# Audio tower with a mixture of experts: two groups of TensorE transposes moved next to other transposes

## What was changed

The transposes of inner values (`transpose_hidden`) move from between the two up projections, and the transposes of gathered rows (`transpose_rows`) move from behind the second, into the second up projection: both stand behind its eight hi products and ahead of its four lo products. In a token tile the transpose of the next tile's patches moves from behind the product with `tail` to directly behind the transposes of inner values. The number of instructions of work is the same.

```diff
--- before.py
+++ after.py
@@ -1203,6 +1203,8 @@
                         pe.wait_ge(T["t_s1"], a + 1)
                     transpose_channels(bank[2], act).then_inc(T["t_htps"], 1)
                 if attend:
+                    if more:
+                        transpose_patches(a + 1)
                     if not ffn:
                         pe.wait_ge(w_F, HEADS)
                     pe.wait_ge(T["t_ysb"], a + 1)
@@ -1212,8 +1214,6 @@
                     if not ffn:
                         pe.wait_ge(s_tail, 16 * len(TAIL_ROWS))
                     MM(bank[4][:], y0[:], tail[:], start=False, stop=True).then_inc(T["t_h2ps"], 1)
-                    if more:
-                        transpose_patches(a + 1)
                 if ffn:
                     pe.wait_ge(T["t_htsb"], f + 1)
                     down_products(bank[6], hT_hl, lambda k, m: sw2_hl[m][:, k, :],
@@ -1267,10 +1267,12 @@
                 o = place * PLACE + k * 2 * BLK + offset
                 return [ring[:, bass.ds(o + m * BLK, n)] for m in range(2)]
 
-            def up(j, place, offset, dst, done):
+            def up(j, place, offset, dst, done, before_lo=lambda: None):
+                def lo_ready():
+                    pe.wait_ge(R["e_xlo"], j + 1)
+                    before_lo()
                 products(dst[:, 0:HID], [([xgT_hl[:, n, k, :] for n in range(2)], weights(place, k, offset, HID))
-                                         for k in range(KT)],
-                         lambda: pe.wait_ge(R["e_xlo"], j + 1)).then_inc(done, 1)
+                                         for k in range(KT)], lo_ready).then_inc(done, 1)
 
             def transpose_hidden(j):
                 pe.wait_ge(R["e_act"], j + 1)
@@ -1295,12 +1297,13 @@
                 pe.wait_ge(R["e_xsb"], j + 1)
                 if before:
                     pe.wait_ge(R["e_act"], j)
+                def transposes():
+                    if before:
+                        transpose_hidden(j - 1)
+                    if after:
+                        transpose_rows(t + c, 1 - c)
                 up(j, place, 0, bank[1], R["e_h1ps"])
-                if before:
-                    transpose_hidden(j - 1)
-                up(j, place, HID, bank[2], R["e_h3ps"])
-                if after:
-                    transpose_rows(t + c, 1 - c)
+                up(j, place, HID, bank[2], R["e_h3ps"], transposes)
                 if before:
                     down(j - 1, place_of(j - 1))
```

## What the kernel has to compute

```python
# L0_tok: 63 windows of 128 samples (stride 64) of each of 64 sequences, times W (512 x 128), plus b
h = patches @ W.T + b                                        # (64, 63, 512)

# L0_attn on layernorm(h), 3 heads, each of width 512
scores = einsum('hbnd,hbmd->hbnm', Q, K) / sqrt(512)
attn = einsum('hbnm,hbmd->hbnd', softmax(scores, axis=2), V)
h = h + mean(attn, axis=0) @ fc_w.T + fc_b

# L0_ffn on layernorm(h): shared expert and top 2 of 8 experts, hidden width 448
scores = softmax(xf @ gate_w); _, sel = top_k(scores + expert_bias, 2)
routed_in = xf[token_idx] * top_scores_sorted[:, None]       # tokens sorted by expert
g = silu(ragged_dot(routed_in, w1, counts)) * ragged_dot(routed_in, w3, counts)
routed_out = ragged_dot(g, w2, counts)
out = (silu(xf @ sw1) * (xf @ sw3)) @ sw2
out = out.at[token_idx].add(routed_out)
return h + out
```

## Where the time went without the edit

| | |
|---|---|
| runs, median (lowest to highest) | 1221.49 us (1217.22 to 1223.75) |
| profiled execution, its own time / its span | 1221.6 / 1219.9 us |
| mean granted clock of TensorE | 0.972 |
| TensorE matmuls busy, share of the span | 1147.4 us (94%) |
| TensorE weight loads | 986.3 us (81%) |
| VectorE / ScalarE / GpSimd | 47% / 31% / 32% |
| TensorE in the chain that ended last | 84% (DMA 8%, VectorE 4%) |
| TensorE busy, 700 to 1190 us (routed tiles) | 468.42 of 490.00 us |
| TensorE idle at line 1262 until gathered rows had landed | 19.4 us in 8 waits and 9.2 us in 2 waits |
| the same, from 640 us on | 8.7 us in 3 waits |

### One profiled run, no edit

How to read it: one execution, slowest core, us unless ns; L and a number is a source line. 1 busy time by engine, 2 the same in 40 slices (tenths; PEclk the granted TensorE clock), 3 DMA queues, 4 the chain that set the end, 5 groups by cost and what they waited for, 6 DMA issues and landing times.

```text
span 1219.9 us, 22494 instructions
## 1 busy us (share of the span) xinstructions
PE 1147.4 (94%) x6538; PEld 986.3 (81%) x6539; DVE 576.9 (47%) x1453; ACT 373.8 (31%) x940; POOL 392.9 (32%) x533
## 2 busy tenths in 40 slices
PE   8999999999999999975799999999889999999865
PEld 7868888888888888855688888888778888888754
DVE  0356666666666666679333333333223333333312
ACT  2234444444444444424221221221111221221201
POOL 1132322223333232323243343343233443343321
PEclk9999999999999999997899999999989999999978
DMA  9315555555555555549883333334943333333782
GB/s 339 138 62 199 188 194 192 195 183 181 181 181 181 194 196 195 189 171 347 253 244 60 69 60 61 69 61 90 354 90 66 69 58 62 69 60 60 218 246 27
DMA packets 51975, 184.59 MB, mean 151 GB/s; under 512 B 6900, under 2 KB 11508, under 8 KB 44150
## 3 DMA queue, kind: packets, MB, share of 16 engines
q1 hardware_dynamic: 36086, 147.13, 35.0%
q0 software_dynamic: 15872, 37.24, 16.7%
HBM read 102.52 MB, written 81.79 MB: 151 GB/s over the span
## 4 chain that ended last, share of the span: by engine, by line
PE 84%; DMA 8%; DVE 4%; issue 2%; SPq 1%; POOL 1%; ACT 0%; DVEq 0%; POOLq 0%; ACTq 0%
PE bank L1098 16%; PE bank L1099 15%; PE bank L1102 15%; PE bank L1116 11%; PE bank L1120 5%; DMA ring<-expert_parts 3%; PE bank L1108 3%; PE bank L1065 3%; DMA rows_out<-acc,s_idx 3%; PE bank L1262 2%; PE bank L1151 2%; PE bank L1121 2%; PE bank L1117 2%; PE bank L1196 2%; DMA h<-xn_rows,g_idx 2%; PE bank L1145 2%
## 5 line engine op out<-in xcount | busy, mean ns | idle before, releaser
L1098 PE MATMUL bank<-ring,xnT_hl 128*128 x560 | 213.2, 381 | 14.3 <-DMA ring<-expert_parts 11.9
L1099 PE MATMUL bank<-ring,xnT_hl 128*128 x560 | 205.2, 366 | 0.0
L539 POOL DMA_INDIRECT rows_out<-acc,s_idx x70 | 112.3, 1604 | 215.8 <-DVE acc L1005 215.8
L474 POOL TENSOR_TENSOR blk_hl<-cutting,blk_hl 128x1408 fp32r<-128x1408 f32 x32 | 103.0, 3218 | 208.5 <-ACT blk_hl L634 208.5
L692 ACT ACTIVATE hT_hl<-bank 128x512 fp32r<-128x512 f32 x70 | 42.0, 600 | 360.8 <-PE bank L1109 360.8
L1102 PE MATMUL bank<-ring,xnT_hl 128*128 x560 | 136.6, 366 | 0.0
L1014 DVE TENSOR_TENSOR hT_hl<-bank,hT_hl 128x512 fp32r<-128x512 f32 x70 | 48.4, 691 | 182.2 <-ACT hT_hl L692 182.2
L1098 PEld LDWEIGHTS bank<-ring,xnT_hl 128*128 128x128 f32 x560 | 106.8, 191 | 26.3 <-issue 17.4
L1116 PE MATMUL bank<-ring,hT_hl 128*128 x420 | 117.4, 416 | 2.1 <-issue 1.3
L1099 PEld LDWEIGHTS bank<-ring,xnT_hl 128*128 128x128 f32 x560 | 106.8, 191 | 8.6
L1102 PEld LDWEIGHTS bank<-ring,xnT_hl 128*128 128x128 f32 x560 | 106.3, 190 | 7.2
(11 more groups left out here) (242 smaller groups left out, 2182.9 us busy)
## 6 DMA issues: line engine op xcount, KB each, us to landing
expert_parts<-blk_hl SPq DMA_DIRECT2D x32, 1408.0 KB, 5.8
ring<-expert_parts SPq DMA_DIRECT2D x24, 1408.0 KB, 8.8
cutting<-in_wpack SPq DMA_DIRECT2D x32, 704.0 KB, 7.5
xn_rows<-xn SPq DMA_DIRECT2D x32, 256.0 KB, 5.2
rows_out<-acc SPq DMA_DIRECT2D x32, 256.0 KB, 4.3
ring<-expert_parts SPq DMA_DIRECT2D x8, 704.0 KB, 8.0
ring<-expert_parts SPq DMA_DIRECT2D x16, 224.0 KB, 8.6
fold<-in_WqT SPq DMA_DIRECT2D x3, 1024.0 KB, 8.9
```

The lines of the kernel that those rows point to most:

```text
L474: nc.gpsimd.tensor_tensor(blk_hl[:, 1, :], blk_raw, part(blk_hl, 0), ALU.subtract).then_inc(c_lo, 1)
L539: pool.indirect_dma_start(out=out[:, :], out_offset=bass.IndirectOffsetOnAxis(ap=s_idx[:, 0:1], axis=0), in_=y_sb[:], in_offset=None, comp ...
L1098: MM(dst, x[0], w[0], start=start and n == 0, stop=False)
L1099: MM(dst, x[0], w[1], start=False, stop=False)
```

## Forecast, written ahead of the run

The prediction took TensorE to bound the kernel in both places, working in 94% of the span. It summed 1221.5 - 1 + 2 + 3 to 1225 us, with a range of 1217 to 1232 us.

## Measured

New time over old: 1.0242, so slower.

| | before | after |
|---|---|---|
| median of the runs | 1220.36 us (1217.22 to 1223.75, 4 runs) | 1250.86 us (1249.28 to 1254.95, 4 runs) |
| ratio after / before | | 1.0242, 95% interval 1.0221 to 1.0263 |
| profiled execution, its own time / its span | 1221.6 / 1219.9 us | 1251.8 / 1250.1 us |
| start of the token tiles (first product of line 1141) | 60.03 us | 64.03 us |
| from the start of the token tiles to the first transposed rows (line 1262) | 528.8 us | 538.9 us |

The kernel became 30.5 us slower. The spans differ by 30.2 us: 4.0 before the first token tile, 10.1 in the token tiles, 14.9 in the routed tiles, the rest at the end.

A forecast was written before the change was run, and what follows sets the result against it.

The forecast's parts named there:

- So it is done after 1.23 us, and nothing waits.: Routed tile: inner values transposed 1.68 us ahead of the down projection; ScalarE's copy ends after 1.23 us, so no wait.
- Nothing to gain from gathering the transposes: Switches between transposes and products: 0.01 us saved for each of some 100 switches, -1 us.
- Late gathers: Routed tiles with late gathered rows: four lo products no longer hide 0.8 us of the wait; ten waits, +2 us.
- the slower case: Routed tiles: nine gather waits lose 0.8 us each, 7 us; 1232 us in all; chance of over 0.5% slower 0.25.
- The layer norm's chain in the token tiles: Token tile: patch transpose ahead of the products the layer norm waits for; 0.1 us later in 30 tiles, +3 us.

## Review

### Why the prediction was wrong

The prediction was 1225 us with a range of 1217 to 1232; the kernel took 1250.86 us against 1220.36, a loss of 30.5 us. (The terms of the sum, 1221.5 - 1 + 2 + 3, make 1225.5.) The main cause is in the routed tiles: with the inner values transposed 1.6 us later, ScalarE's copy of them ends only when the down projection is about to start, and TensorE's sequencer, which stands at the wait for that copy, can't work ahead. What it still has to do until the next tile's first product, address arithmetic and two register loads, takes 2.8 us (3.2 with the loop's branch), and the array's down projection only 2.6 us. Before the change this stretch took 3.3 us as well, but began 1.9 us ahead of the array. The tile grows from 8.27 to 8.38 and 8.72 us in turn. With the inner values alone moved the kernel took 1239.97 us, 17.0 above before; with the whole change, but one register load less and two loads moved ahead of the wait in six tiles of eight, it took 1234.85 us, 16 less than with the change, and those six tiles were at 8.27 us again.

**"So it is done after 1.23 us, and nothing waits."** This is the step that failed: that ScalarE's copy of the inner values is done in time and so delays nothing. The copy's end was right: it came at 1134.87 us, 1.31 us after the first transpose and before the array wanted it at 1135.24. But it was compared with the array's use alone. The one that had to be early was the sequencer, which before the change was past this wait 1.9 us ahead of the array. In the sum the term is missing; it measures 17 us with the inner values alone moved, and 14.9 us in the routed tiles of the profiled execution of the whole change.

**Nothing to gain from gathering the transposes (-1 us).** Right in substance. In the kernel after, eight transposes and four lo products take 1.68 us (1133.56 to 1135.24), which leaves 0.88 for the transposes, 0.11 each as before. In the kernel with fewer register loads, which has the array's order of the whole change, the undisturbed tile takes 8.27 us as before, so there is no gain from fewer switches to be seen either.

**Late gathers (+2 us, in the slower case 7).** Not seen in the time. With only the row transposes moved, so that the rows are needed 0.8 us earlier, the kernel took 1222.11 us against 1223.01, ratio 0.9998 (0.9981 to 1.0015), with the tile at 8.27 us. TensorE's waits for gathered rows did add up to more in the profiled executions, 34.0 us with the rows alone moved and 30.5 with the whole change against 28.6 before, but the routed tiles of the first of them were not longer for it (602.3 us from the first to the last transposed rows, against 603.6).

**The layer norm's chain in the token tiles (+3 us).** The mechanism holds in the trace. In the kernel after, VectorE's normalised rows and TensorE's transposes of them stand like this:

```profile
484.00 0.81 DVE L908 TENSOR_SCALAR xn<-bank,small 128x512 f32<-128x512 f32 x1 [0.76 <-POOL small L482]
...
484.42 0.39 PE L1141 MATMUL bank<-small 128*128 128x132 f32 x2
484.87 0.66 PE L1145 MATMUL bank<-ident,xn 128*128 128x128 f32 x4
```

The rows are ready at 484.81 us and the transposes start 0.06 us later; the tile grew by 0.12 us, from 14.62 to 14.74. From the start of the third token tile to that of the last it is 428.4 us instead of 423.9, so 4.5 us more. With the patches moved in the loop alone the kernel was 5.6 us slower (ratio 1.0050, 1.0031 to 1.0069), so this term was forecast somewhat too small.

**The first two token tiles (not in the sum).** Here the patches had not landed when the loop of work reached them. Before, their transpose waited 1.15 us, at a place where only the small product behind it was held. Moved ahead of the products of the attention, it held all of them, and a wait of the layer norm followed (start and duration in us):

```profile
78.42 0.33 PE L1127 MATMUL bank<-ident,small 128*128 128x128 f32 x1 [3.88 <-DMA small<-in_x]
78.52 0.62 PE L1098 MATMUL bank<-F_hl,YT_hl 128*128 128x512 f32 x1
78.94 0.63 PE L1099 MATMUL bank<-F_hl,YT_hl 128*128 128x512 f32 x1
...
85.41 1.07 PE L1145 MATMUL bank<-ident,xn 128*128 128x128 f32 x4 [2.54 <-DVE xn L908]
```

From the start of the first token tile to that of the third it is 37.2 us instead of 32.2, 5 us more. By the runs it is about 8: patches moved everywhere 13.5 us above before, patches moved in the loop only 5.6. The other 3 us are not settled. Nor are the 4.0 us ahead of the first token tile in the profiled execution: the order of work there is the same, and TensorE's granted clock was 0.66 between 50 and 60 us against 1.00 before. The kernel with the patches alone moved shows the same 4.0 us and the same 0.66 in its profiled execution, which may be part of its 13.5; in the six other kernels that were run that stretch is only 0.5 to 1.6 us longer than before, whether they move the patches or not, with a clock of 0.83 or 1.00 there.

In the trace of the kernel after, the wait on a register operation held everything behind it from 1133.1 to 1134.9 us. With the same wait put on the weight load of a tiny product ahead of the down projection (1256.15 us, no gain) the register operations behind it were held just as well: they started at 1133.1 us in that trace, 0.05 after the copy's end.

### What to carry to other kernels

In the routed tiles here, where TensorE's work is addressed by registers, its sequencer had a budget of its own: 2.8 to 3.2 us behind the wait against 2.6 us of the array. In such a kernel, add up the sequencer's register loads (0.73 us each with their arithmetic here) and address computations (0.12 us each here) between a wait and the next use, and compare that with the array's work in the same stretch, not just the wait's end with the array's. In this kernel a step moved closer to its consumer was harmless only where the sequencer, too, passed the wait early; "issue" in front of a product was the sign that it did not. Moving register loads ahead of the wait helped only with one load dropped as well: with three in a row one of them was stretched to up to 1.0 us, and the kernel stayed at 1252.6 us. A load that is waited for early in a loop must be checked in the first tiles too, where it has not had a whole tile to land: here the first wait for patches was 3.88 us, against 1.15 at the old place.

### What the runs showed of the hardware

- In these traces a semaphore wait of TensorE held its sequencer, on a register operation and on the weight load of a tiny product too. The first address computation of the down projection starts 0.04 us after the end of ScalarE's copy in 63 of 70 routed tiles of the kernel before and 64 of the kernel after, and 0.05 us after it in 65 of 70 with the wait on the weight load.
- In the routed tiles the sequencer was never more than 16 weight loads ahead of the array: from an address computation to the weight load that it belongs to, at most 16 others started, in the kernel before (in 447 of 1610) as in the kernel after (in 7 of 1610). When it reached the load of the down projection's place, just 16 weight loads with their products were still to start ahead of the down projection in 62 of 70 tiles of the kernel after (15 or 16 in 62 of 70 of the kernel before). For example it began at 1132.4 us, where four hi products, eight transposes and four lo products were left. What sets this distance no run shows.
- A register load from SBUF took 0.30 us in the median of the 176 from 700 us on in the kernel after. From 700 us on, 2 of 176 such loads took over 0.4 us in the kernel after, but 41 of 176, up to 1.0 us, in the kernel that makes three of them in a row ahead of the wait. Why is open.
- In the kernel after, behind the wait of 3.88 us for patches, products of 512 columns started 0.43 us apart (78.52, 78.94, 79.37), where those of the same lines at 494 us start 0.23 apart. The mean granted clock was 0.54 from 78.4 to 82.0 us, and 0.23 / 0.54 is 0.43. In the window from 80 to 90 us (engine busy us, then granted clock, DMA share and GB/s) it was 0.72, against 0.98 in the kernel before:

```profile
80.00:90.00 10.00, 7.46 (x41) 6.22 (x40) 3.74 (x14) 2.03 (x6) 1.11 (x2) 0.72 0.10 33
```
